# Ternary units clipped a slot behind their scaling, constants in three groups, folds between chunks

## The diff under test

The 18 constants come in three groups with a semaphore each: four on ScalarE's queue ahead of its work, twelve on SyncE's behind the first five loads of the stream, gamma and beta ahead of W_D. The first casts and matmuls no longer wait for all of them, and VectorE takes all low parts of the first input and of W_in, of which GpSimd had about half. The steps that fold the gate weights run ahead of or between chunks 0 to 7. A t2 unit is clipped and cast in the slot after the one that scales it; some tile pieces move a slot on, and pB_l is made ahead of the pieces beside it. build_stream is unchanged. Left out of the diff: the semaphores' declarations, and pool_lo_weight, which goes.

```diff
@@ -125,7 +125,8 @@
-LAST_SLOT = 24 * NAG + 28
+LAST_SLOT = 24 * NAG + 30
@@ -389,9 +392,25 @@
+    def sp_consts_mid(sp):
+        for dst, src in ((s_idf, id_f32), (s_hsel, hsel), (s_qmask, qmask), (bbc, b_B_cols),
+                         (bgate, b_gate), (s_boutc, b_out_cols), (hsA[0], hs_init),
+                         (hsA[1], hs_init), (s_convw, convw), (s_convb, convb)):
+            sp.dma_start(out=dst[:], in_=src[:]).then_inc(c_mid, 16)
+        sp.dma_start(out=xtm[0:81, :], in_=C_ext[:]).then_inc(c_mid, 16)
+        sp.dma_start(out=CA[0:1, 0:AWM], in_=hs_init[1:2, :]).then_inc(c_mid, 16)
+    def sp_consts_late(sp):
+        sp.dma_start(out=s_gamb[:], in_=gamma_b[:]).then_inc(c_late, 16)
+        sp.dma_start(out=s_betb[:], in_=beta_b[:]).then_inc(c_late, 16)
     def sp_stage_b(sp):
...
         for n in range(len(STREAM) + lag):
+            if n == RS:
+                sp_consts_mid(sp)
+            if n == PLACE["w", 1, 0]:
+                sp_consts_late(sp)
             if n < len(STREAM):
@@ -480,6 +499,7 @@
         tr.then_inc(gt_tr, 1)
+        pe_chunk(pe, 5)
         pe.wait_ge(g_fill, 3)
@@ -496,6 +516,8 @@
             mm.then_inc(freed("it", 0, c), 1)
+            if c in (2, 5):
+                pe_chunk(pe, 6 + c // 3)
         pe.wait_ge(wgt_ev, 1)
@@ -573,12 +595,15 @@
     def pe_stage_b(pe):
-        pe.wait_ge(const_ld, 16 * NCONST)
-        for slot in range(8):
-            pe_chunk(pe, slot)
-            pe_fold_b(pe, slot)
-        mm = pe.nop()
-        mm.then_inc(gt_mm, 1)
+        pe_chunk(pe, 0)
+        pe.wait_ge(c_early, 16 * NEARLY)
+        for c in range(8):
+            pe_fold_b(pe, c)
+            if c in (1, 3, 5):
+                pe_chunk(pe, (c + 1) // 2)
+        pe.nop().then_inc(gt_mm, 1)
+        pe_chunk(pe, 4)
+        pe.wait_ge(c_mid, 16 * NMID)
         pe_fold_rest(pe)
@@ -720,12 +745,14 @@
         v.memset(ab[:, 0:8 * GM], 0.0).then_inc(setup_v, 1)
-        v.wait_ge(const_ld, 16 * NCONST)
+        for h in range(2):
+            dve_lo_stream(v, "xo", 0, h)
+        for c in range(8):
+            dve_lo_weight(v, 0, c)
+        v.wait_ge(c_mid, 16 * NMID)
         v.tensor_scalar(s_qm127[:], s_qmask[:], 127.0, None, OP.mult).then_inc(setup_v, 1)
         v.wait_ge(setup_v, 5)
-        dve_lo_stream(v, "xo", 0, 0)
-        for c in range(0, 8, 2):
-            dve_lo_weight(v, 0, c)
+        v.wait_ge(c_early, 16 * NEARLY)
         v.wait_ge(ca_hi, 3)
@@ -734,15 +761,18 @@
                       ).then_inc(g_fill, 1)
-        for slot in range(8):
+        for slot in range(5):
             dve_slot(v, slot)
...
                       ).then_inc(g_fill, 1)
+        dve_slot(v, 5)
         v.wait_ge(bias_mm, 1)
...
         v.tensor_add(bG[0:S, :], bG[0:S, :], ps_g[1][0:S, 1:2]).then_inc(bias_v, 1)
+        for slot in (6, 7):
+            dve_slot(v, slot)
         v.wait_ge(wg_hi, 1)
@@ -813,17 +843,17 @@
                       ).then_inc(lad_v, 1)
-        t = tile_piece(slot, 6)
+        t = tile_piece(slot, 7)
         if t is not None:
...
             v.tensor_reduce(lc[0:e, 6:7], ab[0:e, :], AX, OP.max).then_inc(lad_v, 1)
-        t = tile_piece(slot, 7)
+        t = tile_piece(slot, 8)
         if t is not None:
...
             v.reciprocal(lc[0:e, 9:10], lc[0:e, 8:9]).then_inc(lad_v, 1)
-        t = tile_piece(slot, 8)
+        t = tile_piece(slot, 9)
         if t is not None:
@@ -832,19 +862,9 @@
-    def dve_beside(v, slot):
-        g, r = divmod(slot, 24)
-        if r in (10, 12) and g + 1 < NAG:
-            dve_lo_stream(v, "xo", g + 1, (r - 10) // 2)
-        if 8 <= slot < 16:
-            dve_lo_weight(v, 2, slot - 8)
-        if r == 22 and g + 1 < NAG:
-            dve_u(v, "xo", g + 1)
-            dve_scan(v, "xo", g + 1)
-        if r == 23 and g + 1 < NAG:
-            dve_hs_lo(v, g + 1)
-        u = tern_at(slot)
+    def dve_unit(v, slot):
+        u = tern_at(slot - 1)
         if u and u[0] == "t2":
@@ -852,6 +872,19 @@
                             ).then_inc(freed(*u), 1)
+    def dve_beside(v, slot):
+        g, r = divmod(slot, 24)
+        if r in (11, 13) and g + 1 < NAG:
+            dve_lo_stream(v, "xo", g + 1, (r - 11) // 2)
+        if 8 <= slot < 16:
+            dve_lo_weight(v, 2, slot - 8)
+        if r == 22 and g + 1 < NAG:
+            dve_u(v, "xo", g + 1)
+            dve_scan(v, "xo", g + 1)
+        if r == 0 and 1 <= g < NAG:
+            dve_hs_lo(v, g)
         if slot == FIN_SLOT:
@@ -881,13 +914,12 @@
                             ).then_inc(xp_ev, 1)
-            if m < 7:
-                dve_beside(v, slot)
+            dve_unit(v, slot)
             v.wait_ge(xp_hi, c + 1)
             v.tensor_sub(pB_l[:, s_], zS[g % 2][:, s_], pB_h[:, s_]).then_inc(xp_lo, 1)
-            if m == 7:
-                dve_beside(v, slot)
+            dve_beside(v, slot)
         elif ph == 1:
+            dve_unit(v, slot)
             if m < 7:
@@ -900,10 +932,12 @@
                                    zS[g % 2][:, s_], OP.add, OP.add).then_inc(z_ev, 1)
+            dve_unit(v, slot)
             dve_beside(v, slot)
...
         dve_start(v)
+        v.wait_ge(c_late, 16 * NLATE)
         for slot in range(8, LAST_SLOT):
@@ -1080,29 +1114,25 @@
     def act_start(a):
-        for dst, src in ((bmt, B_cols), (s_binc, b_in_cols), (s_idf, id_f32), (bbc, b_B_cols),
-                         (wigt, ig_cols), (wfgt, fg_cols), (bgate, b_gate), (s_hsel, hsel),
-                         (s_qmask, qmask), (s_boutc, b_out_cols), (hsA[0], hs_init),
-                         (hsA[1], hs_init), (s_gamb, gamma_b), (s_betb, beta_b),
-                         (s_convw, convw), (s_convb, convb)):
-            a.dma_start(out=dst[:], in_=src[:]).then_inc(const_ld, 16)
-        a.dma_start(out=xtm[0:81, :], in_=C_ext[:]).then_inc(const_ld, 16)
-        a.dma_start(out=CA[0:1, 0:AWM], in_=hs_init[1:2, :]).then_inc(const_ld, 16)
+        for dst, src in ((s_binc, b_in_cols), (bmt, B_cols), (wigt, ig_cols), (wfgt, fg_cols)):
+            a.dma_start(out=dst[:], in_=src[:]).then_inc(c_early, 16)
         act_hi_stream(a, "xo", 0, 0)
...
             act_hi_weight(a, 0, c)
-        a.wait_ge(const_ld, 16 * NCONST)
+        a.wait_ge(c_mid, 16 * NMID)
         a.activation(CA[0:32, :], xtm[0:32, :], AF.Copy).then_inc(ca_hi, 1)
...
                      ).then_inc(ca_hi, 1)
-        for slot in range(8):
+        for slot in range(4):
             act_slot(a, slot)
...
         a.activation(t_s[0:S, :], ps_tr[0:S, :], AF.Copy).then_inc(gt_ev, 1)
+        for slot in range(4, 8):
+            act_slot(a, slot)
         wait_used(a, "it", 0, 7)
@@ -1127,7 +1157,7 @@
-        t = tile_piece(slot, 5)
+        t = tile_piece(slot, 6)
         if t is not None:
@@ -1145,7 +1175,7 @@
                         ).then_inc(r1_st, 16)
-        t = tile_piece(slot, 9)
+        t = tile_piece(slot, 10)
         if t is not None:
@@ -1341,15 +1365,14 @@
     def pool_stage_b(gp):
-        gp.wait_ge(setup_v, 5)
-        pool_lo_stream(gp, "xo", 0, 1)
-        for c in range(1, 8, 2):
-            pool_lo_weight(gp, 0, c)
         for i in range(NPRE):
             pool_lo_stream(gp, "xq", i, 1)
+        gp.wait_ge(setup_v, 5)
+        gp.wait_ge(c_late, 16 * NLATE)
         for slot in range(8, LAST_SLOT):
             g, r = divmod(slot, 24)
-            u = tern_at(slot)
+            pool_tile(gp, slot)
+            u = tern_at(slot - 1)
             if u and u[0] == "t2":
@@ -1357,7 +1380,6 @@
                                ).then_inc(t2_cast, 1)
-            pool_tile(gp, slot)
...
         gp.wait_ge(stage_done, 1)
```

More of the change, by code:

```diff
@@ L265, in build_nc @@
     stage_done = sem("stage_done")
-    const_ld = sem("const_ld")
+    c_early = sem("c_early")
+    c_mid = sem("c_mid")
+    c_late = sem("c_late")
     st_ld = [sem(f"st_ld{i}") for i in range(RS)]
@@ L339, in build_nc @@
     out_st = [sem(f"out_st{i}") for i in range(2)]
-    NCONST = 18
+    NEARLY, NMID, NLATE = 4, 12, 2
     LV, LA, LG = 11, 3, 12
@@ L1283, in pool_lo_stream @@
                       ).then_inc(freed(kind, g, h), 1)
[L1285 to L1289, removed]
     def pool_tile(gp, slot):
```

## The computation

```python
xp = x @ W_in + b_in
Bx = (xp @ W_B + b_B) @ B_mat
ig, fg = sigmoid(xp @ W_ig + b_ig), sigmoid(xp @ W_fg + b_fg)
hs = scan(h = fg_t * h + ig_t * Bx_t)
y = tanh(hs @ C_mat + (xp @ W_D + b_D)) @ W_out + b_out + xp
x = layernorm(x + layernorm(y) * gamma + beta)
def bit_linear(x, w):           # activations to 8 bits by row, weights to -1, 0, 1 by the mean of |w|
    return act_quant(x) @ weight_quant(w).T
h = silu(depthwise_conv1d(bit_linear(x, w1), conv_w, conv_b))
out = layernorm(x + bit_linear(h, w2))
```

## Where the time went without the edit

| what | before |
|---|---|
| time, median of 3 (lowest to highest) | 1405.67 us (1369.1 to 1445.97) |
| profiled execution: its time, its span | 1366.29 us, 1364.7 us |
| busy: PE, PE weight loads, DVE, ACT, POOL | 82%, 62%, 63%, 54%, 17% |
| chain that ended last, by engine | PE 49%, DVE 15%, issue 14%, ACT 11%, DMA 5% |

### Its profile

One profiled execution on the slowest core, in us unless ns is written; L12 is line 12 of the kernel. 1 busy time (PEld: TensorE's weight loads), 2 busy tenths in 40 slices (PEclk: granted clock), 3 DMA queues, 4 the chain that ended last, 5 costly groups with the idle time before them and its releaser, 6 DMA issues.

```text
span 1364.7 us, 25866 instructions; the slowest of 8 cores (1353.8 to 1364.7 us)
## 1 busy us (share of the span) xinstructions
PE 1119.1 (82%) x8427; PEld 841.9 (62%) x8427; DVE 854.8 (63%) x1548; ACT 737.0 (54%) x1171; POOL 236.8 (17%) x397
## 2 busy tenths in 40 slices
PE   0987799999987786899996036588898989898977
PEld 0446588888876675798885025455565656565633
DVE  2215636363655645656453529898988989898940
ACT  2216647575643553634131228686867768686841
POOL 2105001111233434532112200000000000000011
PEclk9989799999989887899998569899999989898989
DMA  6557777877686785751011165110122120201012
GB/s 200 163 176 238 213 215 232 247 235 244 192 227 186 204 235 156 244 194 58 25 55 41 45 165 156 48 29 1 63 43 59 32 65 26 72 18 48 17 62 78
DMA packets 88127, 170.80 MB, mean 125 GB/s; under 512 B 33581, under 2 KB 51681, under 8 KB 87994
## 3 DMA queue, kind: packets, MB, share of 16 engines
q1 hardware_dynamic: 78738, 146.06, 37.1%
q10 hardware_dynamic: 9256, 23.09, 4.8%
HBM read 133.17 MB, written 29.65 MB: 119 GB/s over the span
## 4 chain that ended last, share of the span: by engine, by line
PE 49%; DVE 15%; issue 14%; ACT 11%; DMA 5%; POOL 3%; ACTq 1%; SPq 1%; DVEq 1%; POOLq 0%
PE ps_a L563 11%; PE ps_a L564 10%; PE ps_a L565 10%; PE ps_o L610 6%; PE ps_m L629 5%; DVE hpre L939 3%; ACT sc_a L1220 2%; DMA o_t<-r_hbm 2%; ACT hq_b L1242 2%; DVE sc_a L920 2%; DVE hq_i L966 1%; DVE sc_a L928 1%; ACT hact L1231 1%; PE ps_tr L472 1%; PE ps_tr L494 1%
## 5 line engine op out<-in xcount | busy, mean ns | idle before, releaser
L629 PE MATMUL ps_m<-r1qg,w1q 128*128 128x258 bf16 x2048 | 260.7, 283 | 40.7 <-DVE hpre L939 26.3
L629 PEld LDWEIGHTS ps_m<-r1qg,w1q 128*128 128x128 fp8e4 x2048 | 205.0, 101 | 99.2 <-issue 48.2
L610 PE MATMUL ps_o<-w2q,hq_b 128*128 128x512 fp8e4 x1024 | 241.6, 384 | 1.6 <-ACT hq_b L1242 1.6
L1220 ACT ACTIVATE sc_a<-hpre,s_convb,s_cw 128x256 f32<-128x256 f32 x256 | 138.8, 589 | 97.2 <-DVE hpre L939 96.8
L563 PE MATMUL ps_a<-pB_h,WD_hi 128*128 128x256 bf16 (+1 forms) x512 | 143.6, 280 | 38.0 <-DVE pB_l L887 26.6
L563 PE MATMUL ps_a<-X_hi,Win_hi 128*128 128x256 bf16 (+1 forms) x512 | 140.2, 274 | 34.1 <-DVE Win_lo L676 29.1
L610 PEld LDWEIGHTS ps_o<-w2q,hq_b 128*128 128x128 bf16 x1024 | 101.6, 99 | 105.6 <-issue 7.8
L563 PE MATMUL ps_a<-X_hi,Wout_hi 128*128 128x256 bf16 (+1 forms) x512 | 142.8, 279 | 18.6 <-DVE X_lo L894 17.1
L564 PE MATMUL ps_a<-pB_l,WD_hi 128*128 128x256 bf16 (+1 forms) x512 | 144.1, 281 | 0.0
L565 PE MATMUL ps_a<-pB_h,WD_lo 128*128 128x256 bf16 (+1 forms) x512 | 143.6, 281 | 0.0
L564 PE MATMUL ps_a<-X_lo,Wout_hi 128*128 128x256 bf16 (+1 forms) x512 | 143.0, 279 | 0.0
(11 more groups left out here) (143 smaller groups left out, 1936.6 us busy)
## 6 DMA issues: line engine op xcount, KB each, us to landing
stream<-w1t_f SPq DMA_DIRECT2D x64, 512.0 KB, 6.0
stream<-w2t_f SPq DMA_DIRECT2D x64, 512.0 KB, 5.3
stream<-xo_fm SPq DMA_DIRECT2D x16, 520.0 KB, 4.7
stream<-xq_fm SPq DMA_DIRECT2D x16, 520.0 KB, 5.0
xtm<-x_tm ACTq DMA_DIRECT2D x16, 512.0 KB
r_hbm<-ab ACTq DMA_DIRECT2D x16, 512.0 KB
o_t<-r_hbm SPq DMA_DIRECT2D x16, 512.0 KB, 4.3
out_tm<-o_t SPq DMA_DIRECT2D x16, 512.0 KB, 2.8
```

The costliest lines, as they stand in the source:

```text
L610: mm = pe.matmul(ps_o[:, nh * 512:(nh + 1) * 512], hq_b[g % 2][:, c * GW + si * 128:c * GW + si * 128 + 128], w2q[:, c * H + nh * 512:c * ...
L629: mm = pe.matmul(ps_m1[n % 2][:, i * 512:i * 512 + HW], w1q[:, c * DH + m * 128:c * DH + m * 128 + 128], r1qg[L % 2][:, c * RQW + 1:c * RQ ...
L1220: a.activation(sc_a[n % 2][:, i * GW:(i + 1) * GW], hpre[n % 2][:, i * HW + 1:i * HW + 1 + GW], AF.Identity, bias=s_convb[:, m:m + 1], sca ...
```

## Timing with the edit

Run time went down by 4.7%.

The changed kernel takes 1303.64 us (median of 4, 1301.78 to 1305.15), against 1387.38 us (median of 4) for the kernel before. Some executions of before ran with one die at a lower granted clock; the ratio leaves those out: 0.9534, 95% interval 0.9504 to 0.9565, faster by 4.7%. The profiled executions took 1366.29 and 1303.81 us, 62.5 us apart.

The account below looks back on a forecast made before the run. It took the first stage to be held by constants at the start and by TensorE's waits for pB_l and X_lo in the ternary units. 1366.3 us less 12 and 22 gives 1332; it predicted 1335 us, 1312 to 1376.

Parts of the forecast that it names:

- the start: Start of the first stage: first matmul chunk 9 us sooner, bounded by W_in loads; chunks 5 to 7 in fold waits, 3 us.
- the ternary units: First stage, about 330 to 560 us: about 60% of TensorE's 36.5 us of waits for pB_l and X_lo goes, 22 us.
- The place of pB_l: Ternary units: pB_l made ahead of the tile pieces instead of behind them, one reason given for the 22 us.
- The strongest way to no gain: ScalarE, VectorE and GpSimd handoff keeps its length slot by slot; twelve constants ahead of the sixth load delay W_in: 1366 us.

## Review

### Why the prediction was right about the direction and too small

The forecast was faster, 1335 us within 1312 to 1376. Faster held. The time of 1303.64 us lies 8 us below the range, and the gain between the profiled executions was 62.5 us where 34 was summed, 12 for the start and 22 for the ternary units.

**Main cause.** An engine waited for another within the slot in which both work on the same piece, above all for the clip of a ternary unit. In a slot of before, VectorE waited for ScalarE to scale the unit of the same slot, with the next eviction of TensorE's results behind it: 41.0 us between 330 and 560 us, and 2.5 in after. With the clip and cast of the unit put back alone into the changed kernel it took 1354.88 us, 51.2 more, and that wait was back at 61.8 us. This shows the clip to be necessary. It is not sufficient: moved alone on the kernel before, it gave 23.5 us of the 50.1 that all changes of the slots give. There other handoffs of the same kind were left: ScalarE's Abs waited 15.5 us for columns that GpSimd makes in the same slot, and VectorE 12.3 us for the high parts of the input. Clip, tile pieces a slot apart and low parts a slot behind, on the kernel before, took 1319.82 us, against 1318.70 with all changes of the slots. The gain comes from taking these handoffs away together: all else without the clip gained 13.9 us over before, about the 15.1 us that the start is worth by itself.

**The start, forecast at 12 us: right in size, a little low, and its cause is shown only in part.** The forecast had the first W_in chunk 9 us sooner without the wait for all constants, and 3 us more from chunks put between the fold steps. The first gates came 15.6 us sooner, and the kernel with the changes of the slots alone took 15.1 us more than with the start too. The first W_in chunk's last step came 10.8 us sooner; with the folds put back the kernel took 3.5 us more, close to the noise. The claim that loads of W_in, not constants, would bound the first chunk is what the chain of after shows: 9.99 us of W_in, then casts. One reading was off: the last constant was not in flight behind the weight stream. Between 15 and 24 us of before all 1.24 MB moved were on ScalarE's queue, the constants' own, where gamma and beta are 512 KB each, and the stream's queue moved nothing. And one part of the change had no term in the sum: it took GpSimd off the low parts of W_in. Two on VectorE took 6.25 us beside GpSimd's before, and one takes 1.24 us alone in after. No run put back the constants or GpSimd's share by itself, so how the 10.8 us divide is open.

**The ternary units, forecast at 22 us: the step that failed.** The forecast took away 60% of TensorE's 36.5 us of waits for VectorE's low parts, because the tile work of VectorE and ScalarE remains, and the slots gained 48.7 us. That work did remain, with VectorE's busy time over the slots going from 309.1 to 317.0 us, yet in the same 230 us window 7.0 us of the waits stayed, 19%. The work itself was not what held TensorE: with VectorE busy for 317.0 of 536.10 us, TensorE stood idle for only 9.3 us of the slots. So 29.5 us of waits went in the window where 22 was forecast. The window also left out waits elsewhere in the slots: over all of them TensorE's idle time fell by 37.0 us, from 46.3.

**The clock, a term that was missing.** The prediction quoted a granted clock of 0.55 in a stall and put no price on it. Over the slots the same 4741 matmuls were busy 11.7 us less, with the granted clock at 0.99 instead of 0.95. Matmuls of 256 columns started 0.21 us apart in the stretches at the lower of the two levels (1.2 GHz), which stand behind stalls of TensorE, and elsewhere 0.11 us, the upper (2.4 GHz). Of the steps between starts in the slots 135 were at 0.21 us before and 51 after; 84 fewer, 0.107 us each, give an estimated 9 of the 11.7 us. 37.0 and 11.7 are the 48.7 us of the slots.

**The place of pB_l, named as a reason: wrong.** The low part pB_l is made ahead of the tile pieces in the changed kernel; put behind them again it cost nothing, 1304.20 us.

**The strongest way to no gain, a handoff that keeps its length when pieces are only moved: half right.** It was a handoff in each slot; moving the consumer one slot behind took it out of VectorE's loop. The other half, twelve constants that delay W_in, came in part and was outweighed. SyncE issued the sixth load at 12.28 us, behind the constants, though the VectorE subtraction that frees its buffer had ended at 8.76 us (SPq is SyncE issuing transfers; after, start us, us):

```profile
7.52 1.24 DVE L695 TENSOR_TENSOR X_lo<-stream,X_hi 128x1040 bf16<-128x1040 f32 x1 [5.49 <-ACT X_hi L1079]
...
12.28 5.00 SPq L427 DMA_DIRECT2D stream<-W_in  x5
```

The eight loads of W_in took 9.3 us from issue to landing (median) against 5.3 before. Still the chain reaches the first chunk's last step 10.8 us sooner. No run issued the constants in another place.

**What stays open.** On the kernel before, the clip alone took 1346.21 us and clip, pieces and low parts together 1319.82, so 26.4 us lie between. No run put the pieces alone beside the clip on the kernel before. In the changed kernel the tile pieces put back cost 9.0 us, GpSimd's cast put ahead of its pieces 4.0, close to the noise, and the low parts nothing. That pieces and order cover for each other is argued from Abs's wait: 15.5 us with both as before (with the clip alone), 4.7 with the pieces put back and 5.3 with the order, and none among the waits of after. How the start's 10.8 us divide between the constants and GpSimd's share of the low parts is open too.

### What to carry to other kernels

Where engines run a loop of slots in order, look for a consumer that stands in the slot of its producer: its wait is paid with everything behind it on that engine. Put it a slot behind, and look for the next such pair before judging, since one removed alone may show only half its worth (here 23.5 of 50.1 us). When a stall of TensorE goes, count also the matmul time that a lower clock cost after it: compare busy time at equal instruction counts (here 11.7 us beside 37.0 us of idle time).

### What the runs showed of the hardware

VectorE slowed strongly beside GpSimd. Before, two subtractions of W_in's low parts on VectorE took 6.25 us beside GpSimd's; in after, VectorE alone, one took 1.24. In after a subtraction of only 16x256, which takes 0.42 us (median of 8), was held as long as GpSimd's add:

```profile
393.57 2.52 POOL L1320 TENSOR_TENSOR xtm<-xtm,s_betb 128x1024 f32<-128x1024 f32 x1
393.91 2.46 DVE L739 TENSOR_TENSOR hsA<-gs,hsA 16x256 bf16<-16x256 f32 x1
```

The Trainium skill's page "SBUF — State Buffer", section "Who interferes with whom", says that a VectorE instruction with two SBUF inputs contends with a GpSimd instruction that reads SBUF, and that issue order decides which of the two blocks. These rows agree: the subtraction starts 0.34 us behind the add and ends 0.28 us after it (396.37 and 396.09). No run here tried the slots with that add moved.
